# How many spans of edges are summed by buckets in each layer of a three-layer graph network: seven, fourteen and fifteen in place of five, thirteen and fifteen

**Trace summary.** One profiled execution on the slowest core, in us unless ns is written; L12 is line 12 of the kernel. 1 busy time (PEld: TensorE's weight loads), 2 busy tenths in 40 slices (PEclk: granted clock), 3 DMA queues, 4 the chain that ended last, 5 costly groups with the idle time before them and its releaser, 6 DMA issues.

```text
span 1836.7 us, 30160 instructions
## 1 busy us (share of the span) xinstructions
PE 1617.8 (88%) x8940; PEld 1220.0 (66%) x8940; DVE 1104.4 (60%) x2963; ACT 1164.6 (63%) x2050; POOL 1357.8 (74%) x1378
## 2 busy tenths in 40 slices
PE   7947899998999998689999999989589998999884
PEld 4524665655666665368877877767368888878784
DVE  7988667898987785120146776666020056677753
ACT  3579234765779888288855544444378877787650
POOL 5777577777777777577777777777577777777775
PEclk9969555998999999889999999999789999999985
DMA  8512233544445555696644434344596643333343
GB/s 272 203 46 65 70 95 81 167 142 135 135 148 160 160 179 175 190 290 189 203 139 116 125 108 122 113 127 148 167 298 196 197 115 99 104 99 105 103 113 109
DMA packets 197337, 266.68 MB, mean 145 GB/s; under 512 B 38620, under 2 KB 150368, under 8 KB 197172
## 3 DMA queue, kind: packets, MB, share of 16 engines
q1 hardware_dynamic: 149524, 173.27, 29.1%
q0 software_dynamic: 43840, 89.72, 19.4%
q10 hardware_dynamic: 3808, 1.71, 0.4%
HBM read 183.04 MB, written 81.52 MB: 144 GB/s over the span
## 4 chain that ended last, share of the span: by engine, by line
PE 47%; DVE 19%; POOL 14%; issue 8%; ACT 6%; DMA 3%; DVEq 2%; SPq 1%; POOLq 0%; ACTq 0%
POOL ring L1083 14%; PE psD L1396 8%; PE psGR L1314 6%; PE psRB L1314 6%; PE psB L1396 5%; DVE V L2072 5%; PE psD L1464 4%; PE psB L1367 3%; PE psT L1449 3%; PE psB L1368 3%; DVE S L2014 2%; ACT oT L1599 2%; PE psB L1464 2%; DMA aring<-a_dram 2%; ACT oT L1602 1%
## 5 line engine op out<-in xcount | busy, mean ns | idle before, releaser
L1083 POOL DMA_INDIRECT ring<-ytab,idxc x1274 | 1246.9, 979 | 421.8 <-issue 379.7
L1396 PE MATMUL psD<-afull,xs 128*128 128x488 f32 (+1 forms) x1078 | 337.3, 440 | 35.5 <-ACT afull L1622 17.4
L2153 DVE TENSOR_SCALAR okb<-odd_h,reck 128x429 fp32r<-128x429 f16 (+2 forms) x450 | 286.3, 685 | 121.0 <-PE psD L1464 101.3
L1622 ACT ACTIVATE afull<-aring 128x976 fp32r<-128x976 uint8 (+3 forms) x250 | 232.6, 991 | 50.5 <-PE psD L1396 20.7
L1396 PEld LDWEIGHTS psD<-afull,xs 128*128 128x128 f32 (+1 forms) x1078 | 209.8, 200 | 76.4 <-DVE xs L2191 20.1
L1314 PE MATMUL psGR<-S,ring 128*128 128x68 f32 (+2 forms) x1288 | 187.4, 295 | 30.9 <-DMA ring<-ytab,idxc 25.1
L1314 PEld LDWEIGHTS psGR<-S,ring 128*128 128x128 f32 x1288 | 183.1, 213 | 42.5 <-issue 31.5
L1314 PEld LDWEIGHTS psRB<-S,ring 128*128 128x128 f32 x1260 | 176.1, 210 | 30.6 <-issue 23.0
L1314 PE MATMUL psRB<-S,ring 128*128 128x68 f32 (+2 forms) x1260 | 178.7, 291 | 19.9 <-DMA ring<-ytab,idxc 18.7
L1590 ACT ACTIVATE V<-V,val 128x25 f16<-128x25 f16 (+3 forms) x384 | 116.7, 442 | 117.8 <-DVE V L2048 117.8
L1464 PE MATMUL psD<-okb,gs 128*128 128x428 f32 (+2 forms) x700 | 183.6, 385 | 2.6 <-ACT gs L1660 1.4
(11 more groups left out here) (258 smaller groups left out, 2592.6 us busy)
## 6 DMA issues: line engine op xcount, KB each, us to landing
ytab<-yst SPq DMA_DIRECT2D x144, 256.0 KB
aring<-a_dram SPq DMA_DIRECT2D x96, 244.0 KB
ring<-ytab,idxc POOLq DMA_INDIRECT x1274
S<-s_dram SPq DMA_DIRECT2D x88, 138.0 KB
a_dram<-aring SPq DMA_DIRECT2D x48, 244.0 KB
aring<-a_dram SPq DMA_DIRECT2D x24, 488.0 KB
S<-s_dram SPq DMA_DIRECT2D x66, 174.0 KB
hrows<-yst SPq DMA_DIRECT2D x96, 64.0 KB
```

The costliest lines, as they stand in the source:

```text
L1083: e.indirect_dma_start(rows_at(n, i, m), None, Y[li % 2], bass.IndirectOffsetOnAxis(ap=idxc[0:m, t:t + 1], axis=0)).then_inc(landed(n), 16)
L1396: last = e.matmul(bank[:, 0:KD], xs[0:m, s, i, :], a, start=(i == 0 and s == 0), stop=(i == NB - 1 and s == 1))
L1622: e.activation(afull[:, n % AF, 0:m, :], counts(it[1], cc % AS)[:, o:o + m, :], ACT.Copy).then_inc(q["s_cv"], 1)
L2153: last = e.tensor_scalar(run3(okb[:, n % 3 * 2 + j, 0:NR * c + 1]), keys_of[c], reck[:, at:at + 1], None, ALU.is_equal)
```

**Timings so far.**

| engine | busy us | share of the span | instructions |
|---|---|---|---|
| PE (TensorE) | 1617.8 | 88% | 8940 |
| DVE (VectorE) | 1104.4 | 60% | 2963 |
| ACT (ScalarE) | 1164.6 | 63% | 2050 |
| POOL (GpSimd) | 1357.8 | 74% | 1378 |

**Reference program.**

```python
def _rgcn_conv(x, edge_index, edge_type, W, root, bias):
    src, dst = (edge_index[0], edge_index[1])
    x_src = x[src]
    out = x @ root + bias
    for r in range(N_REL):                      # 4
        mask = (edge_type == r).astype(x.dtype)
        s = jax.ops.segment_sum(x_src * mask[:, None], dst, num_segments=N_NODES)
        c = jax.ops.segment_sum(mask, dst, num_segments=N_NODES)
        mean = s / jnp.maximum(c, 1.0)[:, None]
        out = out + mean @ W[r]
    return out
x0 = x
for l in range(N_LAYERS - 1):                   # N_LAYERS = 3
    x = jax.nn.relu(_rgcn_conv(x, edge_index, edge_type, weights[l], roots[l], biases[l]))
x = _rgcn_conv(x, edge_index, edge_type, weights[-1], roots[-1], biases[-1])
out = _layernorm(x0 + x)
```

**Patch.** The first layer sums seven spans (the sixth and seventh by buckets), the second fourteen, the third fifteen as before. The spans gathered straight from `x` are now the eighth to tenth. The bins of the sixth and seventh span are made in the first layer, those of the fourteenth in the second. The weights `1/count` of seven to nine spans, where it was five, have a tile of their own, and VectorE waits, before it writes the first bucket keys, for the last conversion of the dense counts.

```diff
-WINDOWS = (5, 13, 15)
+WINDOWS = (7, 14, 15)
...
-        assert self.W[0] <= self.D
...
-        for w in range(pl.D, W):
-            assert li
...
-        cinvr = sb("cinvr", [P, -(-DN // 3), P])
-        quarter = lambda w: 32 * (w % 3 if w < DN else (w - DN) % 3)
-        assert W - DN <= 3 * NR
+        cinvr = sb("cinvr", [P, -(-pl.W[0] // 3), P])
+        quarter = lambda w: 32 * (w % 3)
+        NCI = 3 * -(-pl.W[0] // 3)
+        assert W - NCI <= 3 * NR
 
         def weights_of(w):
             a = quarter(w)
-            return cinvr[a:a + NR, w // 3, :] if w < DN else wt[a:a + NR, 0, (w - DN) // 3, :]
+            return cinvr[a:a + NR, w // 3, :] if w < NCI else wt[a:a + NR, 0, (w - NCI) // 3, :]
...
                             spread = None
+                            if w in pl.built[li]:
+                                e.wait_ge(q["s_cv"], piece_no[li, ("C", w, NPC - 1)] + 1)
                             keys(duo_no[li, DN, 0])
```

**Outcome.** New time over old: 1.0128, so slower.

The change made the kernel slower: 1863.46 us median (1859.65 to 1864.47) beside 1839.35 us for the kernel before, a ratio of 1.0128 with a 95% interval of 1.0115 to 1.0141. In the two profiled executions the span went from 1836.7 to 1858.1 us, or 21.4 us more.

A forecast was written before the change was run, and what follows sets the result against it. The prediction took GpSimd's gathers and TensorE to share the first layer's limit, with TensorE ending it after the change. It summed 1840 + 15 (first layer) - 8 (second), third unchanged, to 1847 us, range 1815 to 1870.

The forecast's parts named there:

- GpSimd's gathers and TensorE share the limit in the first layer: First layer, kernel before: GpSimd issues gathers without pause, 1.3 us each; TensorE is 92 to 96 us busy of every 100.
- TensorE ends the layer after the change: First layer from 300 us: TensorE needs 477 us of work, the gathers only 449, so TensorE, not GpSimd, finishes last.
- TensorE's extra work: First layer: two bucket spans, about 124 matmuls each at 0.149 us, about 18.5 us a span, 38 us in all.
- The step that failed: First layer from 300 us: 477 us of TensorE work at 98% busy is 487 us, plus 18 us idle: 505.
- 18 us of idle at the layer's end: First layer's end: some 18 us of TensorE idle, where the blocks wait for the last sums, stay.
- the layer's term: First layer: 505 us from 300 us on, 15 us longer than before.
- -8 us: Second layer: 8 of the 15 us of freed gathers are expected as gain.
- the third 0: Third layer: keeps its gathers and its time.
- 9 us had been reckoned: Second layer: one span more, less five groups' bins and three gathered groups; about 9 us more TensorE, fitting its slack.
- the 15 us of gathers freed there: Second layer: three groups of 4 gathers dropped, 12 x 1.28 = 15 us of GpSimd freed.
- The way to the other side: First two layers: TensorE hides slack, packing is tight, most of 56 us freed is won, about 1800 us; faster 0.31.

The follow-up runs named there:

- the other order: Changed kernel with the schedule's price of a first-layer gather 1.45 instead of 1.36, so gathered groups are summed later, same work: 1863.48 us, ratio 1.0127.

**Why the direction was right and the size was not.**

The main cause of the loss is that the first layer now ends with TensorE's work on two more spans, while the gathers that they replaced mostly turned into waiting. These two are bucket spans: TensorE picks and sums their rows with matmuls, and no gather is needed. They replace eight gathered groups of edges, 32 gathers of GpSimd. Behind the layer's five dense spans, which are matmuls with a matrix of counts, the two took 65.4 us, with TensorE busy for 59.6 of them; the kernel before had 31 us of gathers there. GpSimd's wait for the next layer's table grew from 10.1 to 74.0 us. The layer grew by 27.3 us (from 590.3 to 617.6 us), with 36.8 us more of TensorE busy time. With the two spans added and the eight groups gathered all the same, the kernel took 1870.8 us; the change, without these gathers, took 1863.5 us. Once the spans are there, dropping 32 gathers of 1.25 us each is worth only 7 us.

1. The prediction held that GpSimd's gathers and TensorE share the limit in the first layer, and that TensorE ends the layer after the change. The second half was right: GpSimd's wait at the layer's end, 10.1 us before, is 74.0 us after. The first half was too even. With the eight groups merely left out the kernel took 1812.7 us, and the fifth dense span ended at 729.9 us in place of 733.1, though the last gather came 33 us earlier: the dense spans do not follow the gathers. What the gathers held was mainly the part behind the dense spans, 31 us of them, and the layer became 24.1 us shorter, 20.9 us of it there.

2. TensorE's extra work was priced at 38 us for the layer, from 124 matmuls a span at 0.149 us each. By these two figures it is 37 us; measured, 539.9 to 576.7 us of busy time, 36.8 us. This term was right.

3. The step that failed turned busy time into length. From 300 us on it took TensorE to be 98% busy with its 477 us of work, which leaves 10 us idle, and then added 18 us of idle at the layer's end: 505 us, 15 more than the 490 of the kernel before. No reason was given for the 98%; the trace of the kernel before has TensorE busy for 92 to 96 us of every 100 from 300 to 700 us. Measured: up to the end of the last span TensorE was busy for 466.7 of 492.1 us, which is 94.8% and 25.4 us idle. Behind it came another 16.4 us of idle, near the 18. Up to 817.3 us, which answers to 790 us in the kernel before, that makes 517.3 us, with 475.5 us busy. So the work and the end were right, the idle time between was 15 us too small, and the layer's term was +27 us and not +15.

4. Why the share stayed there is shown in part. All seven runs other than the kernel before kept 39 to 45 us of TensorE idle time in the first layer, whatever the work: 566.3 us long with 526.8 busy without the eight groups and without the two spans, 625.4 with 583.4 with both, 617.6 with 576.7 for the change, 620.1 with 574.7 in the other order, 618.3 with 575.5 with half the sum matmuls left out, 617.0 with 575.2 with half the key builds left out, and 616.3 with 573.5 with both halves out. The kernel before had 50.4 us. Of the 9.4 us by which the change had less, 8.0 us lie between 300 us and the end of the dense spans (27.7 us idle before, 19.7 after); no run shows why. An added span does not use up the rest of this idle time. In the stretch of the two spans TensorE was busy for 59.6 of 65.4 us; with half of their sum matmuls and half of their key builds left out the stretch still took 60.7 us, and the kernel 1859.2 us. So the length follows TensorE's work only in part there, and what else holds it, ScalarE's comparison, the table's blocks or a load, stays open. This bears on how a busy share is read. The Trainium skill, Perfetto Trace Analysis, section "Identifying the Most-Contended Engine", says that a matmul busy share is not a good measure of how close TensorE is to its roofline, since pipelined matmuls look smaller in the trace. The trace agrees: four sum matmuls in a row, of 0.36 us each, were busy for 0.93 to 0.95 us together, and where two of the four were left out, the other two were mostly busy for 0.56 us.

5. The second layer was given -8 us and the third 0. They changed by -5.6 and -0.3 us. In the second, TensorE's busy time rose by 1.7 us only (497.5 to 499.2), where 9 us had been reckoned, but the layer did not get shorter by more: GpSimd's wait at its end grew from 11.0 to 23.6 us, so most of the 15 us of gathers freed there went into waiting too.

6. The way to the other side, in which both layers follow the gathers to about 1800 us, did not come about. Spreading the gathered groups' sums to the layer's end, with the same work, left the kernel at 1863.5 us, and even with the eight groups left out and no span in their place it took 1812.7 us.

**What to carry to other kernels.**

That an engine never waits does not make it the one that sets the length: look for what comes last at the end of the stage, and at how far it outlasts the next engine, for no more than that can be won (here 31 us of gathers behind the dense spans, and 24 us won of the 41 us left out). Where the engine that takes the work over is as busy as here, 92 to 96 us of every 100, price the added work as length and keep the idle time that the stage has, unless a row shows that it can be used; here 36.8 us of work made the layer 27.3 us longer, where the prediction had 15. Two parts of a change that touch different engines can be put in a square of four runs, which shows at once, as here, that a saving is worth 24 us alone and 8 us with the other part.

**What the runs showed of the hardware.**

Matmuls in a row overlap in the trace, so leaving out half of them does not take off half of their busy time. The 100 sum matmuls of the two spans had 24.3 us busy, 0.243 us each; with 50 of them left out the rest had 15.9 us, 0.318 us each. From 775 to 790 us, at a granted clock of 1.00 in both runs, one such matmul took 0.36 us in either (medians 356 and 359 ns). What changed is that four of them in a row became two. First the changed kernel, then the run with half the sums:

```profile
775.49 0.95 PE L1462 MATMUL psD<-okb,gs 128*128 128x428 f32 x4
```

```profile
775.59 0.56 PE L1463 MATMUL psD<-okb,gs 128*128 128x428 f32 x2
```

The clock differed between the two runs as well, but from a point ahead of the first sum matmul. In the run with half the sums TensorE was busy for 3.50 of the 5 us from 725 us on and for 3.58 of the next 5, and the granted clock of the 5 us from 735 us on was 0.50, the lower of its two levels, 1.2 GHz. The first sum matmul of that run starts only at 738.3 us. In the changed kernel TensorE was busy for 2.33 of the 5 us from 725 us on, the clock was down for a part of the next 5 (0.66), in which TensorE was busy throughout, and from 735 us on it was 1.00. With half the keys left out, and every matmul there, the 5 us from 730 us on were granted at 0.50. First the run with half the sums, then the changed kernel, in the view by stretch:

```profile
730.00:735.00 5.00, 3.58 (x20) 2.92 (x20) 4.86 (x13) 2.79 (x4) 0.00 (x0) 0.81 0.27 89
735.00:740.00 5.00, 5.00 (x19) 3.48 (x19) 2.39 (x7) 2.55 (x9) 0.00 (x0) 0.50 0.10 36
```

```profile
730.00:735.00 5.00, 5.00 (x23) 3.77 (x22) 4.01 (x13) 3.83 (x10) 0.00 (x0) 0.66 0.02 4
735.00:740.00 5.00, 5.00 (x35) 3.92 (x35) 3.98 (x10) 2.49 (x8) 0.00 (x0) 1.00 0.40 137
```
